# Decoder block on one core: combined mixing matmuls, early weights, and shorter root chains

### Which function is being tuned?

```python
# block 1: latent attention, 16 heads, causal
q = rmsnorm(x @ q_a_w.T) @ q_b_w.T ; kv = rmsnorm(ckv) @ kv_b_w.T
scores = einsum('bhqd,bhkd->bhqk', query, key_s) * SCALE      # causal
attn = einsum('bhqk,bhkd->bhqd', softmax(scores), v) @ o_w.T
x = layernorm(x + attn)
# block 2: per batch entry, two quantised linears with silu(gate) * up between
s = sqrt(max(amax_x, EPS) / max(amax_w, EPS)); s = max(s, EPS)
xs, ws = x / s, w * s                                          # then row scales, round, clip to 127
x = layernorm(x + quant_linear(silu(gate) * up, ctx))
# block 3: 8 experts, weights from a router
inh = sigmoid(x @ Wr / temperature)                            # zone, ranking of 8, fallback, sums
out = einsum('bte,betd->btd', weights, (silu(x @ Wg) * (x @ Wu)) @ Wd)
x = layernorm(x + out)
```

### What does the change do?

- The probabilities that are turned for mixing are kept for both heads of a pair. One mixing per two heads, in two halves of the queries, each matmul with both heads side by side, replaces one mixing per head. In every second step the next query comes ahead of the projection of tiles 2 and 3.
- The weights of the quantised block are loaded into a region of their own during the last pair of heads. The loads of queries and output weights of attention change their order and share memory.
- The norm factors and the norm of the first two batch entries move to the end of the attention phase; those of the other two are spread over the quantised block. The largest values of x are taken first, those of the weights after.
- The inverse roots of the quantised block, eleven linked VectorE instructions each, become a root on ScalarE with one refining step on VectorE.
- In the expert phase the four router steps and the sums of x for the last pair are placed at other points, and in the very first turn two tiles of x are split ahead of a late step.

```diff
@@ -506,8 +505,8 @@
         neg_max = m.sb("neg_max", [P, 2, QB])
         row_sum = m.sb("row_sum", [P, 2, QB])
         row_inv = m.sb("row_inv", [P, 2, QB])
-        pt_hi = m.sb("pt_hi", [P, sum(SEEN)], F32R)
-        pt_lo = m.sb("pt_lo", [P, sum(SEEN)], F32R)
+        pt_hi = m.sb("pt_hi", [P, 2, sum(SEEN)], F32R)
+        pt_lo = m.sb("pt_lo", [P, 2, sum(SEEN)], F32R)
         mix_hi = m.sb("mix_hi", [P, 2, S], F32R)
         mix_lo = m.sb("mix_lo", [P, 2, S], F32R)
         score = m.banks("score_bank", 3)
...
+        HALVES = (mixed, outp)
+        MIX = ((0, 0, 1), (1, 0, 1), (0, 1, 2), (1, 1, 2), (1, 3, 2), (1, 2, 3))
+        def half_of(half):
+            return HALVES[half][:].rearrange("p (h n) -> p h n", h=2)
+        def mix_rows(half, k):
+            first = max(2 * half, k)
+            at = sum(S - i * P for i in range(k)) + (first - k) * P
+            return slice(at, at + (2 * half + 2 - first) * P), slice((first - 2 * half) * P, 2 * P)
+        def mix_at(x, half):
+            return x[:, :, 2 * half * P:(2 * half + 2) * P]
         def turned_at(k):
...
             return bank[:, at:at + S - k * P]
+        def kept(name, shape, words):
+            g.kept_at += 4 * words
+            return m.at(name, shape, F32, g.kept_at - 4 * words)
+        w1 = m.at("w1_rows", [P, PAIR, KD, D], F32, g.weights_at)
+        w2 = m.at("w2_rows", [P, PAIR, KD, INNER], F32, g.weights_at + PAIR * KD * D * 4)
+        g.early_weights = w1, w2
+        g.kept_at = nc.sbuf_base
+        g.norm = (g.stats, kept("norm_mean_var", [P, NT, 2], 2 * NT), kept("norm_inv", [P, NT], NT),
+                  kept("norm_variance", [P, NT], NT), kept("norm_t", [P, NT], NT), kept("norm_carry", [P, 2], 8))
+        g.shift = kept("norm_shift", [P, NT], NT)
         fold_in, rope_in = g.fold_in, g.rope_in
...
+            for p in range(NP):
+                sp.wait_ge(wq_ready, 2 * p + 2)
+                sp.wait_ge(wr_ready, p + 1)
                 load_outputs(p)
+                if p + 1 < NP:
+                    sp.wait_ge(wo_ready, 2 * p + 2)
+                    load_queries(sp, g, io, p + 1)
+            sp.wait_ge(front_mm, FRONT * (NP - 1) + front_index(NS - 2, True) + 1)
+            for w, sem, name in ((w1, g.w1_in, "w_gate_up"), (w2, g.w2_in, "w_down")):
+                for u in range(PAIR):
+                    sp.dma_start(w[:, u], io[name].rearrange("b (t p) n -> b p t n", p=P)[u]).then_inc(sem[u], 16)
         def over_pairs(engine, pair):
             pair(0, True, False)
...
@@ -690,18 +721,17 @@
                     if k != 1:
                         last.then_inc(turn_mm, 1)
-            def mix(j, s, n_out):
-                b = s // 2
-                past(pe, mix_ready, j)
-                if n_out is not None:
-                    pe.wait_ge(out_added, n_out)
-                for i, (k, ready) in enumerate(((0, 1), (1, 2), (3, 2), (2, 3))):
+            def mix(n, b, j):
+                past(pe, out_added, QB * n)
+                for i, (half, k, ready) in enumerate(MIX):
                     pe.wait_ge(turn_lo, 3 * j + ready)
-                    t = b * QB + k
-                    last = split_matmul(nc, mixed[:, k * P:S], g.val_hi[:, t, :], g.val_lo[:, t, :],
-                                        pt_at(pt_hi, k), pt_at(pt_lo, k), i == 0, i == QB - 1)
-                last.then_inc(mix_mm, 1)
+                    rows, cols = mix_rows(half, k)
+                    tile = b * QB + k
+                    last = split_matmul(nc, half_of(half)[:, :, cols], g.val_hi[:, tile, :], g.val_lo[:, tile, :],
+                                        pt_hi[:, :, rows], pt_lo[:, :, rows], k == 0, k == (2 if half else 1))
+                    if k == (2 if half else 1):
+                        last.then_inc(mix_mm, 1)
             def project(n, tiles):
...
@@ -747,19 +777,18 @@
                                 pe.wait_ge(wo_ready, 2 * p + 2)
                             project(n, (0, 1))
                         turn(j - 1, s - 1, (2,), NG * (j + 1))
-                        if out:
-                            project(n, (2, 3))
                         if len(uses) > rest and uses[rest][1] == "query":
                             front_one(*uses[rest])
                             rest += 1
-                        mix(j - 1, s - 1, QB * (n + 1) if out else None)
+                        if out:
+                            project(n, (2, 3))
                     for i in range(rest, len(uses)):
                         front_one(*uses[i])
             over_pairs(pe, pair)
             j = NS * NP - 1
             turn(j, NS - 1, (0, 1, 3, 2), NG * (j + 1))
-            mix(j, NS - 1, QB * (B * NP - 1))
+            mix(B * NP - 1, B - 1, j)
             project(B * NP - 1, range(QB))
...
-                nc.scalar.activation(mix_hi[:, h, :], mixed[:], ACT.Copy).then_inc(mix_hi_ready, 1)
+            def mix(n):
+                for half in range(2):
+                    act.wait_ge(mix_mm, 2 * n + half + 1)
+                    nc.scalar.activation(mix_at(mix_hi, half), half_of(half), ACT.Copy).then_inc(mix_hi_ready, 1)
             def pair(p, first, last):
...
             over_pairs(act, pair)
-            turn(NS * NP - 1, (0, 1, 2))
-            mix(NS * NP - 1, 1)
+            turn(NS * NP - 1, 1, (0, 1, 2))
+            mix(B * NP - 1)
+            act.wait_ge(g.factors_ready, 1)
+            for b in range(PAIR):
+                norm_rows(nc, g.norm, g.shift, lambda t: g.res[:, t, :], range(b * QB, b * QB + QB)).then_inc(g.normed_act, 1)
...
                         use(("rope",))
-                        turn(j - 1, (0, 1))
+                        turn(j - 1, 0, (0, 1))
                         if out:
-                            add(n, b, (0, 1), last and s > 1)
-                        turn(j - 1, (2,))
-                        if out:
-                            add(n, b, (2, 3), last and s > 1)
+                            add(n, b, (0, 1))
+                        turn(j - 1, 0, (2,))
                         normalise(j, 1)
                         use(("query",))
-                        mix(j - 1, 0)
+                        if out:
+                            add(n, b, (2, 3), range(QB) if last and s > 1 else ())
                         if s == 5 and not last:
                             split_rotary(p + 1)
                     use(("outw", "wq"))
             over_pairs(dve, pair)
-            turn(NS * NP - 1, (0, 1, 2))
-            mix(NS * NP - 1, 1)
+            turn(NS * NP - 1, 1, (0, 1, 2))
+            norm_factors(nc, g.links, first_part, PAIR * QB, range(1))
+            mix(B * NP - 1)
+            norm_factors(nc, g.links, first_part, PAIR * QB, range(1, 3))
+            norm_shift(nc, g.shift[:, 0:PAIR * QB], first_part).then_inc(g.factors_ready, 1)
             for t in range(QB):
-                add(B * NP - 1, B - 1, (t,), True)
+                add(B * NP - 1, B - 1, (t,), (t,))
         @block.gpsimd
...
@@ -959,13 +998,14 @@
                 rope(n)
-def inverse_root(nc, chain, x, y, t):
+def inverse_root(nc, chain, x, y, t, rounds=range(3)):
     xi, yi = x.bitcast(I32), y.bitcast(I32)
-    chain.link(nc.vector.tensor_scalar(yi, xi, 1, None, ALU.logical_shift_right))
-    chain.link(nc.vector.tensor_scalar(yi, yi, -1.0, float(0x5F3759DF), ALU.mult, ALU.add))
-    for _ in range(3):
+    if 0 in rounds:
+        chain.link(nc.vector.tensor_scalar(yi, xi, 1, None, ALU.logical_shift_right))
+        chain.link(nc.vector.tensor_scalar(yi, yi, -1.0, float(0x5F3759DF), ALU.mult, ALU.add))
+    for _ in rounds:
         chain.link(nc.vector.scalar_tensor_tensor(t, y, -0.5, y, ALU.mult, ALU.mult))
...
+def better_root(nc, chain, x, y, t):
+    chain.link(nc.vector.scalar_tensor_tensor(t, y, -0.5, y, ALU.mult, ALU.mult))
+    chain.link(nc.vector.tensor_tensor(t, t, x, ALU.mult))
+    chain.link(nc.vector.scalar_tensor_tensor(y, t, 1.5, y, ALU.add, ALU.mult))
...
@@ -1017,8 +1083,9 @@
     with ExitStack() as stack:
         m = Space(nc, stack)
         both = range(U)
-        w1 = m.sb("w1_rows", [P, U, KD, D])
-        w2 = m.sb("w2_rows", [P, U, KD, INNER])
+        w1, w2 = g.early_weights
+        assert (nc.sbuf_base + 31) // 32 * 32 <= g.weights_at
...
@@ -1063,7 +1130,7 @@
         def reads_before(c, i):
             return TURNS // 2 * c + KD * i
-        TOPS = ((0, 1), (0, 0), (1, 1), (1, 0))
+        TOPS = ((0, 0), (1, 0), (0, 1), (1, 1))
         def turn_bank(u, i, side, k):
...
                                              bias=round_bias[:, 1:2]).then_inc(turn_read[side][u], 1)
+                act.wait_ge(ratio_ready, RATIOS + i + 1)
+                nc.scalar.activation(root[:, :, 0:n], ratio[:, :, 0:n], ACT.Sqrt).then_inc(root_ready, 1)
                 for u in both:
                     act.wait_ge(spread_mm[u], 2 * (2 * c + i) + 2)
...
+            norm_rows(nc, norm, shift, lambda t: g.res[:, t, :], range(PAIR * QB, NT)).then_inc(normed_act, 1)
```

(116 more changed lines are left out.)

73 lines of the change are left out of this document (29 added, 44 removed).

### Where does the old version spend its time?

How to read it: one execution, slowest core, us unless ns; L and a number is a source line. 1 busy time by engine, 2 the same in 40 slices (tenths; PEclk the granted TensorE clock), 3 DMA queues, 4 the chain that set the end, 5 groups by cost and what they waited for, 6 DMA issues and landing times.

```text
span 2076.6 us, 27440 instructions
## 1 busy us (share of the span) xinstructions
PE 1988.9 (96%) x9817; PEld 1646.2 (79%) x9824; DVE 1335.0 (64%) x2825; ACT 819.1 (39%) x1762; POOL 675.9 (33%) x550
## 2 busy tenths in 40 slices
PE   8899999999999999966799999999999899999997
PEld 6688888888888888855578788878888788888786
DVE  6777777777777777778773344634357845555456
ACT  5444444444444444435333132323335433333332
POOL 2221111111111111102421233133304576667772
PEclk9999999999999999986999999999999999999999
DMA  6000000000000000030202222021202101111101
GB/s 215 27 13 15 14 14 13 14 13 14 13 14 13 14 13 1 1 122 0 92 25 58 81 71 68 14 71 61 71 21 81 42 21 61 41 61 61 61 21 41
DMA packets 63962, 86.61 MB, mean 42 GB/s; under 512 B 16128, under 2 KB 28288, under 8 KB 63872
## 3 DMA queue, kind: packets, MB, share of 16 engines
q1 hardware_dynamic: 50560, 82.27, 11.6%
q10 hardware_dynamic: 13312, 3.15, 0.8%
HBM read 78.07 MB, written 4.19 MB: 40 GB/s over the span
## 4 chain that ended last, share of the span: by engine, by line
PE 45%; DVE 4%; ACT 1%; issue 0%; DMA 0%; ACTq 0%; DVEq 0%
PE ring_bank L91 13%; PE ring_bank L93 13%; PE ring_bank L92 13%; PE side_bank L91 2%; PE side_bank L92 2%; PE side_bank L93 2%; DVE sum_x L2327 1%; PE side_bank L1608 0%; DVE ring_bank L2255 0%; DVE h_lo L2257 0%; ACT h_hi L1936 0%; DMA late_quantised_t<-late_quantised_rows 0%; PE side_bank L1662 0%; ACT L1932 0%; DVE ahead L2211 0%
## 5 line engine op out<-in xcount | busy, mean ns | idle before, releaser
L950 POOL TENSOR_TENSOR qrot_swapped<-qrot_swapped,sin 128x512 f32<-128x512 f32 x31 | 40.2, 1298 | 579.0 <-DVE qrot_swapped L843 579.0
L91 PE MATMUL ring_bank<-hi_down,h_hi 128*128 128x512 f32 x512 | 201.6, 394 | 6.8 <-DVE h_lo L2257 6.8
L785 ACT ACTIVATE probs<-score_bank,neg_max 128x512 f32<-128x512 f32 (+3 forms) x256 | 132.8, 526 | 174.1 <-DVE neg_max L860 174.1
L93 PE MATMUL ring_bank<-hi_down,h_lo 128*128 128x512 f32 x512 | 200.3, 391 | 0.0
L2295 DVE SCALAR_TENSOR_TENSOR res<-ring_bank,weight,res 128x512 f32<-128x512 f32 x128 | 92.0, 748 | 162.5 <-PE ring_bank L93 162.3
L2424 POOL TENSOR_TENSOR lo_gate<-raw_gate,hi_gate 128x512 fp32r<-128x512 f32 x36 | 46.7, 1296 | 382.3 <-ACT hi_gate L1837 380.3
L2255 DVE TENSOR_TENSOR ring_bank<-ring_bank,silu 128x512 f32<-128x512 f32 x72 | 50.2, 697 | 164.1 <-ACT silu L1932 163.8
L91 PE MATMUL ring_bank<-xt_hi,hi_gate 128*128 128x512 f32 x372 | 148.9, 400 | 1.4 <-DVE xt_lo L2171 1.4
L93 PE MATMUL ring_bank<-xt_hi,lo_gate 128*128 128x512 f32 x372 | 145.1, 390 | 0.0
L92 PE MATMUL ring_bank<-xt_lo,hi_gate 128*128 128x512 f32 x372 | 145.0, 390 | 0.0
L1932 ACT ACTIVATE silu<-ring_bank 128x512 f32<-128x512 f32 x72 | 43.1, 598 | 233.5 <-PE ring_bank L93 218.2
(11 more groups left out here) (469 smaller groups left out, 5781.4 us busy)
## 6 DMA issues: line engine op xcount, KB each, us to landing
raw_gate<-in_w_g SPq DMA_DIRECT2D x16, 1024.0 KB, 5.2
raw_up<-in_w_u SPq DMA_DIRECT2D x16, 1024.0 KB, 7.7
raw_down<-in_w_d SPq DMA_DIRECT2D x16, 1024.0 KB, 5.2
res<-in_x SPq DMA_DIRECT2D x4, 1024.0 KB, 9.4
raw_o<-in_w_o_t SPq DMA_DIRECT2D x8, 512.0 KB, 4.0
out_y<-res SPq DMA_DIRECT2D x8, 512.0 KB, 2.9
x_t<-in_x_t SPq DMA_DIRECT2D x3, 1024.0 KB, 6.8
raw_q<-in_wq_nope SPq DMA_DIRECT2D x8, 384.0 KB, 3.3
```

The lines of the kernel that those rows point to most:

```text
L91: nc.tensor.matmul(out, w_hi, x_hi, start=start, stop=False)
L93: return nc.tensor.matmul(out, w_lo, x_hi, start=False, stop=stop)
L785: last = nc.scalar.activation(probs_at(h, q, 0, SEEN[q]), score_at(q), ACT.Exp, bias=neg_max[:, h, q:q + 1], accum_out=row_sum[:, h, q:q + 1])
L950: nc.gpsimd.tensor_tensor(rot_swapped[:], rot_swapped[:], g.sin[:], ALU.mult).then_inc(rope_swapped, 1)
```

### What were the times without the change?

| | value |
|---|---|
| time, median of 3 | 2076.3 us |
| profiled execution: time, span | 2078.47 us, 2076.6 us |
| granted TensorE clock, mean | 0.982 |
| busy: TensorE, VectorE, ScalarE, GpSimd | 1988.9, 1335.0, 819.1, 675.9 us |
| TensorE busy, 300 to 700 us | 399.38 of 400 us, clock 1.00 |
| TensorE / VectorE busy, 900 to 950 us | 29.19 / 42.59 of 50 us, clock 0.73 |
| TensorE / VectorE busy, 950 to 1000 us | 27.62 / 42.31 of 50 us, clock 0.76 |
| TensorE busy, 1000 to 1050 us | 45.87 of 50 us, clock 0.96 |
| TensorE busy, 1600 to 1800 us | 193.48 of 200 us, clock 0.98 |
| first instruction of the quantised block on VectorE | 908.80 us |

### Faster or slower?

Faster: a run takes 0.96% less time than it did.

The changed kernel takes 2057.61 us (median of 4, 2054.52 to 2059.68) beside 2076.95 us for the kernel before: a ratio of 0.9904, 95% interval 0.9888 to 0.992, so 19.3 us faster. Its profiled execution, the fastest of the four, took 2054.52 us with a span of 2052.7 us.

The account below looks back on a forecast made before the run. TensorE, working back to back, was taken to bound attention, and VectorE's chain the quantised block. Gains of 10 + 8.5 + 2.7 + 2 + 1 = 24 us gave 2052 us, between 2044 and 2062.

Parts of the forecast that it names:

- Mixing: Attention's mixing: no matmul under 256 columns with two heads side by side, 0.32 us less per two heads, 32 times, 10 us.
- the forecast's row of one head: Profiled mixing of one head before the change: 1.91 us, from 308.68 to 310.59, with 0.16 us excess from narrow column groups.
- The rival: In the run with each head mixed by itself: new order brings attention's gain, at most 2 us more; no chance given.
- The forecast's way to the other side: Halved rows add 0.6 us wait per two heads, router steps in one block stall TensorE: 2081 us; slower given 0.03.
- Roots: Quantised block: a root's chain of 2.62 us should take about 1.3 with ScalarE's root, three times over: 4 us.
- Start of the quantised block: First reduction, at 915.64 before, can start near 910 with norm and weights ready: 5.6 us.
- The 1 us set aside for the work moved into the block's later waits: Quantised block: work moved into its later waits costs perhaps 1 us, leaving 8.5 us together for the block.
- Expert phase: Expert phase: splitting x earlier gives 2.7 us and spreading the router's steps 2 us.
- the removed wait for x: Expert phase: splitting x ahead of the late step removes TensorE's wait of 2.7 us.
- the spread router: Expert phase: spreading attacks the wait of 5.24 us, but VectorE's total work there stays, so 2 us counted.
- the new order was counted as free: Attention: the new order leaves more time for query and mixed rows, but TensorE hardly waited for them; no size given.
- the end of attention as 1 us of gain: End of the attention phase: gives perhaps 1 us.

### Why was the prediction right, and where it missed?

The forecast was 2052 us, 24 us faster, with a range of 2044 to 2062; the kernel took 2057.61 us, 19.3 us faster, in the first measurement, and 2055.39 us, 23.0 us faster, in a second one.

**The main cause.** The time was gained in four places. With each one taken back alone the changed kernel (2055.39 us) took 10.8 us more (each head mixed by itself again: 2066.22), 6.9 us more by the ratios (weights and norm at the start of the quantised block again: 2062.85, on a chip where the kernel before took 2078.63), 6.4 us more (expert phase as before: 2061.79) and 3.75 us more (roots on VectorE again: 2059.14). The largest is the mixing of two heads side by side: the same number of columns in matmuls that are never narrower than 256, so that two heads take 3.60 us in place of 3.91, 32 times.

**Mixing: right.** The forecast took the time that matmuls of 128 and 256 columns take beyond their columns, 0.16 us a head, and multiplied: 10 us. Two heads went from 3.91 to 3.60 us, and the kernel with the narrow matmuls in the new order gave 10.8 us back. (By the forecast's row of one head two would have gone from 3.82 to 3.50; both came out 0.1 us longer, since the first 512-column matmul of a mixing that stands behind turns of 128 columns is followed after 0.32 us and not after 0.23. The difference is the same.) The rival, that the new order brings the gain, fell with the same run: it takes 800.4 us from the first to the last score, the kernel before 799.6, and the changed kernel 791.1 and 792.4. The forecast's way to the other side, a wait of 0.6 us per two heads for rows that pass ScalarE and VectorE in halves, did not come either: between 112 and 870 us TensorE waits 1.3 us in all. The Trainium skill, "TensorE: Matmul & The Clock Gate", section "Back-to-back issue gap", says that in a stream the spacing of matmuls is set by the weight load and the matmul together. The trace agrees in kind: spacings of 0.11 us at 128 columns and 0.12 at 256.

**Roots: right.** Forecast 4 us for three, measured 3.75. From the ratio to the factor the first one took 3.02 us before and 1.49 after, and the table load of 1.28 us on ScalarE was over before a wait of 9.84 us for the ratio.

**Start of the quantised block: right, 5.6 us forecast, 6.9 measured by taking it back.** From the block's first instruction on VectorE to its first reduction it took 6.8 us before and 0.7 after. TensorE had waited 7.5 us for weights, VectorE had computed norm factors ahead of everything; both are now under attention's last steps. The 1 us set aside for the work moved into the block's later waits was mostly not lost: the first piece ends 0.44 us before ScalarE lets VectorE on (at 937.17, 937.61), and the second one can delay the next clamp by 0.5 us at most (ScalarE done at 966.74, the clamp at 967.25).

**Expert phase: the sum right by luck, its two terms not.** The forecast was 2.7 us for the removed wait for x and 2 us for the spread router, 4.7 together. The kernel with the old expert phase took 6.4 us more, of which the traces show 4.7 to 4.8 in the phase. The removed wait was counted whole, but the wait for h that came with it, 1.3 us, was not: at the same clock the first turns became 1.8 us shorter (613.6 to 611.8), and in five of seven traces with the new attention order the clock at their start was 0.50 to 0.63 in place of 1.00, and they took 613.6 to 614.5 us. For the router the forecast held that the spreading moves VectorE's work without shortening it. It shortens it: from the first router step to the last split of h VectorE took 25.3 us before (1606.54 to 1631.82) and 21.6 after (1584.98 to 1606.54). Before, eight small instructions in that stretch took 1.1 to 1.3 us in place of about 0.2, five of them comparisons, and each began at most 0.25 us behind an instruction of GpSimd and ended with it or just after; in their new place each comparison takes 0.16 to 0.18 us (the first two together 0.28) and all end 3.8 us before GpSimd begins, while six instructions of the later steps now take 1.1 to 1.2 us, among them scalings of 128 x 4 with one input (1.09). Two slow ones fewer are about 2.2 of the 3.7 us, an estimate from these durations; the rest lies in waits, one of 1.19 us for ScalarE among them. From the last plain matmul to the first combined product the phase went from 25.8 to 22.7 us, and to 25.7 with the old order. The Trainium skill, "SBUF — State Buffer", section "Who interferes with whom", says that a VectorE instruction with two inputs in SBUF contends with a GpSimd instruction that reads SBUF. The trace agrees: comparisons of 4 to 28 elements a row begin with a GpSimd instruction of 1.26 to 1.33 us and end with it.

**The step that failed: the new order was counted as free, and the end of attention as 1 us of gain.** The forecast said that TensorE hardly waited for the query and the mixed rows. Between 112 and 870 us that is true (those 1.3 us, and 1.2 before), but not at the two ends. In the first pair the mixing that used to stand behind the query is gone, so TensorE waits 2.07 us for the query's split (1.12 before), and its clock falls to 1.2 GHz behind that: 0.69 to 0.81 of full speed from 100 to 110 us in all six traces with this wait, where the kernel before had 1.00. With nine matmuls in that wait whose results nothing uses the clock stayed at 1.00, and attention took 789.4 us from the first to the last score, in place of 790.6 to 792.4 in five traces without them; that is 10.2 us less than before, the forecast's 10, so by these traces the fall of the clock took 1.2 to 3.0 us of the mixing's gain. At the end of attention both heads' mixing has to wait for the last turned probabilities (2.8 us, 0.9 before). From the last score to the start of the quantised block it took 25.4 us before and 25.2 to 25.3 in the three traces with the new mixing in which the clock stayed at 1.00: the forecast's 1 us is not there. In three others the clock fell (0.85 to 0.89 from 880 to 890 us), and the stretch took 26.7 to 28.1 us, so in place of 1 us of gain there were up to 2.7 us of loss.

**The sum of the parts.** Added up, the four parts come to 27.9 us and the whole to 23.0. The 5 us between them are not a price of the new order: with the new order and the narrow matmuls attention takes 0.8 us more than before (800.4, 799.6) and its end 0.3 us more (25.7, 25.4), the fall of the clock in the first pair included. Between the trace of the kernel before and the first one of the changed kernel the stages add up without a remainder: 0.4 us ahead of the first score, 8.5 in attention, 0.1 at its end, 6.1 up to the first reduction, 3.8 in the rest of the quantised block, 1.8 up to the last plain matmul, 3.1 up to the first combined product and 0.1 behind it, together 23.9. The parts exceed these stages most where the expert phase gave 6.4 us as a kernel and 4.9 here, and mixing 10.8 and 8.5. A ratio's interval alone is 3.3 us to either side, and how much of the 5 us is clock and how much is scatter was not shown.

**The range.** The 19.3 us of the first measurement and the 23.0 of the second differ by 3.7 us, but their intervals overlap (ratios of 0.9888 to 0.992, and 0.9874 to 0.9907). The four times of the first run from 2054.52 to 2059.68 us, and the mean granted clocks go with them, 0.984 for the fastest and 0.980 for the slowest. That the difference is clock is argued from this, not shown.

### What carries over to other kernels?

When TensorE is never idle, look at its groups of narrow matmuls: the spacing of their starts (0.11 us at 128 columns here, 0.12 at 256), not their durations, says whether their width pays, and two independent narrow operands behind the same weights may be put side by side. Small VectorE instructions are worth moving to stretches in which GpSimd rests; look for durations of 1.1 to 1.3 us among ones of 0.2 before a chain is called long. When a wait is removed, look for the one that stands next in line, as its price comes off the gain. A new order has to be walked through at its first and last rounds as well, where the work that used to fill a wait is missing: a wait of 2 us there cost the clock as well.

### What was not expected of the hardware?

A wait of TensorE of 2.07 us, in a stretch that also had shorter ones, was followed by a lower granted clock in every trace that had it (0.69 to 0.81 from 100 to 110 us in six traces of five kernels), and one stream of nine matmuls of 2.20 us in its place prevented that, with a wait of 1.34 us behind it left as it was. The comparison of 128 x 4 elements took 1.26 us beside GpSimd and 0.16 alone.
